# Casting the first tile's rows ahead of a slot's low parts, and asking for their DMA transpose one weight chunk sooner

## The edit

In VectorE's stream, in iteration 15 of the slots, the cast of the first tile's rows comes before the low parts of slot 17 instead of behind them. In the sync engine's stream the transpose of those rows is asked before that of weight chunk 8, and no longer between chunks 8 and 9.

```diff
             for c in range(3 * WN):
-                if c == 3 * WN - 3:
+                if c == 3 * WN - 4:
                     tile_qxT(0, 0)
                 weights_T(c)
...
                 slot_h(t)
+                if u == 2:
+                    tile_qx(0, 0)
                 if t + 2 < NS:
                     slot_xl(t + 2)
-                if u == 2:
-                    tile_qx(0, 0)
```

## The computation

```python
def expert(n, W):                       # W is the expert of the row's token
    return (silu(n @ W.T) * (n @ W.T)) @ W
x = x + expert(layernorm(x), ctx[expert_of(token_id)])
n = layernorm(x)
h = silu(bit_linear(n, w_gate)) * bit_linear(n, w_up)
h = rms_norm(h, ln_weight)
out = x + bit_linear(h, w_down)
# bit_linear(x, w): x rounded to 8 bits with a scale for each row,
#                   w rounded to -1, 0, 1 with one scale, then x @ w.T
```

## Where the time went without the edit

| what | value |
|---|---|
| time, median of 3 runs | 327.11 us (326.74 to 328.61) |
| profiled execution: time, span | 326.71 us, 325.0 us |
| TensorE busy | 302.8 us, 93% of the span |
| VectorE, GpSimd, ScalarE busy | 247.7, 230.4, 215.1 us |
| `gate_up`'s first matmul waits for the DMA transpose of the rows | 1.3 us, once |
| cast of a tile's rows (L1455), seven of them from 154.0 to 220.0 us | 259 ns least, 261 ns median, 439 ns most |
| cast of the first tile's rows | 1.37 us, at 125.55 us |

### One profiled run, no edit

The page is one execution under the profiler, slowest core; times in us unless marked ns, Lnnn a source line. Parts: engine busy times, 40 slices in busy tenths (PEclk is TensorE's granted clock), DMA queues, the critical chain, the costliest instruction groups (busy, mean ns, idle before and its releaser), DMA issues.

```text
span 325.0 us, 5657 instructions
## 1 busy us (share of the span) xinstructions
PE 302.8 (93%) x1505; PEld 150.9 (46%) x1505; DVE 247.7 (76%) x565; ACT 215.1 (66%) x305; POOL 230.4 (71%) x298
## 2 busy tenths in 40 slices
PE   1799889999999999899999999999999999999993
PEld 1645545555455554444443444344444444444441
DVE  5789686657874689737777888989888898986591
ACT  3677678768666855335759777787777867787530
POOL 2255675237677776991588799997899979899554
PEclk9999999999999999999999999999999999999998
DMA  5989789006999388443124424443354424445303
GB/s 203 343 296 389 222 301 391 29 0 110 274 216 242 65 109 206 95 90 57 27 55 83 81 63 101 99 81 91 74 114 98 84 69 94 101 79 113 85 13 132
DMA packets 75615, 43.64 MB, mean 134 GB/s; under 512 B 66048, under 2 KB 66048, under 8 KB 75456
## 3 DMA queue, kind: packets, MB, share of 16 engines
q1 hardware_dynamic: 72784, 34.09, 43.9%
q0 software_dynamic: 2800, 9.18, 8.0%
HBM read 22.81 MB, written 4.19 MB: 83 GB/s over the span
## 4 chain that ended last, share of the span: by engine, by line
PE 44%; DVE 15%; issue 13%; ACT 10%; POOL 9%; DMA 5%; SPq 1%; POOLq 0%; DVEq 0%; ACTq 0%
PE psum L958 24%; PE psum L1018 11%; PE psum L1083 5%; ACT STAGE L770 4%; POOL STAGE L545 4%; DVE STAGE L1465 3%; DMA STAGE<-experts_dram 3%; PE psum L937 2%; DMA CT<-STAGE 2%; PE psum L951 2%; DVE CT L1258 2%; ACT CT L639 2%; POOL out_dram L572 2%; DVE stb L1414 1%; ACT STAGE L753 1%
## 5 line engine op out<-in xcount | busy, mean ns | idle before, releaser
L1018 PE MATMUL psum<-WT,STAGE 128*128 128x512 bf16 x512 | 120.3, 379 | 1.3 <-DMA STAGE<-STAGE 1.3
L545 POOL TENSOR_TENSOR STAGE<-STAGE 128x512 f32<-128x512 f32 x64 | 81.4, 1273 | 24.4 <-DVE STAGE L1465 23.6
L1018 PEld LDWEIGHTS psum<-WT,STAGE 128*128 128x128 bf16 x512 | 49.8, 98 | 62.2 <-DMA WT<-w_tern 1.5
L1083 PE MATMUL psum<-WT,CT 128*128 128x512 bf16 x256 | 64.6, 379 | 1.4 <-DMA CT<-STAGE 1.4
L1465 DVE SCALAR_TENSOR_TENSOR STAGE<-psum,sx,STAGE 128x512 f32<-128x512 f32 x64 | 47.6, 747 | 10.1 <-ACT STAGE L753 8.4
L958 PE MATMUL psum<-CT,xT 128*128 x228 | 52.3, 379 | 2.7 <-DVE CT L1258 1.9
L958 PE MATMUL psum<-CT,hT 128*128 x228 | 52.3, 379 | 0.7 <-issue 0.7
L753 ACT ACTIVATE STAGE<-psum,sx 128x512 f32<-128x512 f32 x64 | 43.0, 675 | 11.4 <-PE psum L1018 8.7
L770 ACT ACTIVATE STAGE<-STAGE,sh 128x2048 int16<-128x2048 f32 x15 | 30.0, 2002 | 27.6 <-DVE sh L1529 27.6
L1083 PEld LDWEIGHTS psum<-WT,CT 128*128 128x128 bf16 x256 | 24.7, 98 | 32.4 <-DMA CT<-STAGE 3.1
L1472 DVE TENSOR_REDUCE sh<-STAGE 128x1 f32<-128x1024 f32 x31 | 37.4, 1207 | 1.8 <-POOL STAGE L545 1.8
(11 more groups left out here) (164 smaller groups left out, 421.0 us busy)
## 6 DMA issues: line engine op xcount, KB each, us to landing
STAGE<-w_gate_dram SPq DMA_DIRECT2D x8, 512.0 KB, 9.3
STAGE<-w_up_dram SPq DMA_DIRECT2D x8, 512.0 KB, 9.0
STAGE<-w_down_dram SPq DMA_DIRECT2D x8, 512.0 KB, 5.1
STAGE<-experts_dram SPq DMA_DIRECT2D x3, 1024.0 KB, 8.5
STAGE<-experts_dram SPq DMA_DIRECT2D x2, 512.0 KB, 9.7
STAGE<-ln_weight_dram SPq DMA_DIRECT2D x1, 1024.0 KB, 5.9
X<-x_dram,idx POOLq DMA_INDIRECT x16, 5.5
STAGE<-STAGE SPq DMA_TRANSPOSE x16, 2.4
```

The source lines that it names most:

```text
L545: nc.gpsimd.tensor_tensor(hw[par][:, c * D:(c + 1) * D], h[:, c * D:(c + 1) * D], lnw[:, c * D:(c + 1) * D], ALU.mult).then_inc(hw_ok, 1)
L1018: done_by = nc.tensor.matmul(ps[pair(n)].rearrange("p (c i) -> p c i", i=P), qxT[par][:, k, :], block_w[:, k, :, :], start=(k == 0), stop= ...
L1083: done_by = nc.tensor.matmul(d_ps[par].rearrange("p (c i) -> p c i", i=P), qT[par][:, k, :], rows_w[:, k, :, :], start=(k == 0), stop=(k = ...
```

## On the chip

The kernel needs nearly the same time, 0.46% less.

With both parts of the change the kernel takes 326.04 us (median of 9 runs, 325.81 to 326.69). In the same comparison the kernel before took 327.94 us (9 runs, 326.74 to 328.61): a ratio of 0.9954 with a 95% interval of 0.9936 to 0.9973. That ratio is 0.46% less (0.27% to 0.64%), or 1.5 us, and the two medians lie 1.90 us apart. The size needs care, because the nine times of the kernel before lie in two groups, four from 326.74 to 327.12 us and five from 327.94 to 328.61 us. A later comparison has 24 more runs of it, with a median of 326.96 us; against that the change is worth 0.92 us, though the two kernels were then not run in one comparison.

What follows compares the result with a forecast made beforehand. TensorE was taken as the bound, with one 1.31 us wait for the first tile's transposed rows. Starting the first gate matmul 0.65 us sooner gave 327.11 - 0.65 = 326.5 us, between 325.6 and 327.6 us.

Steps and rivals of the forecast that it cites:

- TensorE is the bound here, with one hole of 1.31 us in front of the first gate matmul: TensorE waits from 130.48 to 131.79 us for the first tile's transposed rows, then is busy for 20.2 us.
- no more than 1.31 us is to be had there: At TensorE's wait before the first gate matmul, the most the change could win was put at 1.31 us.
- the cast is held while GpSimd works on a weight chunk: On VectorE, the cast started at 124.95 us would still end at about 126.9 us, behind GpSimd's instruction, winning nothing.
- the transpose is asked about 1.6 us sooner: In the sync engine's queue, the rows' transpose is asked at about 126.95 us instead of 128.53 us.
- it lands at about 130.2 us: The DMA transpose of the first tile's rows lands 1.6 us sooner, at about 130.2 us.
- slot 18's statistics and rows come about 0.65 us later: VectorE's later work slips about 0.65 us, so TensorE's slot 18 transposes move from 129.82 to about 130.5 us.
- the gate matmul gains 0.65 us: On TensorE, the first gate matmul starts at 131.1 instead of 131.79 us, 0.65 us less.
- the weight chunk's transpose, now asked behind that of the rows, comes 2 us later and early enough for GpSimd: Weight chunk 8's transpose comes 2 us later, well before GpSimd wants its buffer again.
- the time would be 326.5 us, between 325.6 and 327.6 us: Whole kernel: 327.11 - 0.65 = 326.5 us; chance 0.88 of staying within 0.5%, 0.07 of being faster by more.
- The strongest way to the other side: VectorE's 0.65 us delay runs through the last slots, the sooner transpose wins nothing: 327.8 us; no chance of its own given.

## Afterwards

### Why the prediction came out, and where it was off

The change made the kernel faster by about 0.9 us, and the main cause is the new place of the rows' transpose in the sync engine's queue: with that part alone the kernel took 325.53 us against 326.96 us before, 1.43 us less, and with the moved cast alone 326.99 us. The two parts together took 326.04 us, so the moved cast gives back about 0.5 us of what the queue brings (0.58 us by the traces: the first gate matmul gained 1.46 us with the queue's part alone and 0.88 us with both).

- That TensorE is the bound here, with one hole of 1.31 us in front of the first gate matmul, and that what is won there reaches the end. Right. The gate matmul starts 0.88 us sooner, and the last piece of the chain of waits 0.78 us sooner.
- That no more than 1.31 us is to be had there. Wrong, though it didn't bear on the time forecast. With the queue's part alone the gate matmul started 1.46 us sooner. With the new place in the queue and the cast put ahead of slot 15's gated product it started 2.10 us sooner, as the 0.43 us for which TensorE waited for slot 18's rows can be won, too.
- That the cast is held while GpSimd works on a weight chunk, and so wins nothing by coming sooner. Right, and shown by three places of the same cast. Behind the low parts it took 1.37 us, before them 1.98 us, and both times it ended at 126.92 us, 0.15 us after GpSimd's instruction. Put one instruction sooner still, ahead of slot 15's gated product, so that it met the end of GpSimd's instruction before that one, it took 0.66 us and ended 0.16 us after it. Four of the seven later casts of the same form took 0.26 us. The second tile's cast bears it out: it took 1.81 us before the change and 0.62 us after, and ended 0.15 and 0.14 us after a GpSimd instruction on the weights. The page "SBUF — State Buffer" of the Trainium skill, section "Who interferes with whom", says that a VectorE cast in a mode of two ports and a GpSimd instruction share a port pair, which the first to start keeps for its whole length. By that rule the cast must end just behind the GpSimd instruction wherever it starts within it, and the traces agree with their 0.14 to 0.16 us. No row names the cast's mode; that it was one of two ports is inferred from these waits.
- That the transpose is asked about 1.6 us sooner. Right: 126.94 in place of 128.53 us. That it lands at about 130.2 us was too late. The forecast took 1.6 us off the start of the gate matmul, as if the way from asking to landing kept its length. But that took 2.4 us at the head of the queue, and 3.1 us behind a weight chunk's transpose, so the rows landed near 129.3 us, and near 131.65 us before. This changed nothing in the kernel as built, as TensorE was then waiting for slot 18's rows until 130.4 us.
- That slot 18's statistics and rows come about 0.65 us later. Nearly right: 0.60 us, because the next instruction of VectorE starts up to 0.08 us before the end of the one before it in the records.
- That the gate matmul gains 0.65 us. This is the term that was mis-sized; it gained 0.88 us. I let the gate matmul start when slot 18's transposes end, at 131.1 us. But matmuls that follow one another without a wait overlap in the records: the transposes run from 130.42 to 131.08 us and the gate matmul starts at 130.91 us. A removed wait gives back that 0.17 us of overlap as well. With the 0.05 us of the point before, the sum of 0.65 us becomes 0.87 us.
- That the weight chunk's transpose, now asked behind that of the rows, comes 2 us later and early enough for GpSimd. Right in what counts: it was asked 1.38 us later (128.18 in place of 126.80 us) and landed near 132.5 us. GpSimd wrote that half of its buffer again at 136.85 us, with no wait.
- That the time would be 326.5 us, between 325.6 and 327.6 us. It was 326.04 us, 0.46 us less: 0.2 us by the term above. The rest is within the scatter of the three runs of the kernel before from which the sum started (326.74 to 328.61 us). That it came so near is in part luck, for the scatter could have moved the start of the sum: the kernel before had a median of 327.11 us in those three runs, of 327.94 us in the nine beside the change, and of 326.96 us in 24 later ones. By the ratio to the nine the change is worth 0.27% to 0.64%, more than the 0.2% that 0.65 us are, but five of those nine lay near 328 us, in a group that none of the nine runs after the change fell into.
- The strongest way to the other side was that the late rows of slot 18 travel on through the last slots while the sooner transpose wins nothing, for 327.8 us. With the cast alone moved, exactly these late rows were there (TensorE waited 1.03 us for them in place of 0.43 us), and the time stayed at 326.99 us. They were hidden behind the later transpose. Once the transpose came sooner they did cost time, about 0.6 us, but less than the transpose won.

What the prediction didn't ask is whether the change needed both parts. Its own rows said that the moved cast ends no sooner and costs 0.6 us once the transpose is no longer the last to come. A sum for the queue's part alone could be read from the same rows: the gate matmul right behind slot 18's transposes, at 130.5 us or a little sooner.

### What to carry to other kernels

Take a change of two parts apart and price each by what ends last: here one part removed a wait of 1.3 us, and the other lengthened the wait that lay just ahead of it by 0.6 us, which cost time only because the first part was there. Before an instruction is moved forward, look at what runs on the other engines in its new place. An instruction that lasts five times its usual time and ends with another engine's instruction is likely to be held, as this cast was, and moving it within that instruction only puts the loss on what now stands behind it; moved 0.6 us further ahead, so that it ended in the seam before that instruction, it took the kernel to 324.63 us.

### What the runs showed of the hardware

- A DMA transpose of 128x512 bf16 landed 2.4 us after it was asked when it stood first (2.6 us in the kernel of 324.63 us, with the cast ahead of slot 15's gated product), and 3.1 to 3.2 us after when the transpose of 128x2048 had been asked 1.7 us before it. In the queue's own records its asking took 1.19 us in the one case and 1.92 to 1.95 us in the other.
- A cast that waits for GpSimd can get in between two of its instructions that lie only 0.1 us apart (124.82 and 124.92 us in the kernel of 324.63 us); its record ends at 124.98 us, 0.06 us into the second.
- TensorE's gain was not carried to the end in full once it was larger. With the first gate matmul 2.10 us sooner, in the kernel of 324.63 us, the last piece of the chain of waits started 1.84 us sooner (318.50 in place of 320.34 us), and TensorE had a new wait near the end, for a product of VectorE:

```profile
304.38 1.90 PE L1018 MATMUL psum<-WT,STAGE 128*128 128x512 bf16 x8 [0.24 <-DVE STAGE L1465]
```
